# Eight more wide products from stage 12 on, and one multiplication for each diagonal product

### What is the reference?

```python
# 32 fields, batch 512, 64 numbers a field; 496 pairs (i < j), a 64x64 matrix K for each
e  = stack([tbl_f[ids[:, f]] for f in range(32)], axis=1)   # 512 x 32 x 64
kp = einsum('bpj,ipj->bpi', e[:, ROW], kernel)
z  = sum(kp * e[:, COL], axis=-1)                           # 512 x 496
h  = concatenate([z, dense_ctx], axis=1)                    # 512 x 512
h  = maximum(h @ W_top1 + b_top1, 0)
h  = maximum(h @ W_top2 + b_top2, 0)                        # 512 x 256
y  = h @ W_top3
```

### Which lines change?

From stage 12 on a second group of wide products takes the fields of stages 6 and 7, so a stage there has four wide products in place of two; 112 pairs are wide, not 80, and with the 16 dense columns they fill the last chunk of z, which holds no tiles any more. The row sums are turned by transposes into `f_ps` ahead of the first layer, and copied by ScalarE into chunk 3 of z; the first layer takes the chunks in the order 0, 1, 3, 2. For each stage ScalarE copies one half of `e_pair` into `e_diag`, so that both halves of a diagonal product lie in one 128 x 512 tile and one VectorE instruction multiplies it. The second of the two one-hot buffers lies in product buffers 4 to 7. `z_rows` is not set to zero any more.

```diff
-WIDE_K = (4, 5)
-WIDE_FROM = 6
-WIDE_COLS = len(WIDE_K) * P
-WIDE_PAIRS = (STAGES - WIDE_FROM) * 4 * len(WIDE_K)
+WIDE_GROUPS = ((4, 6), (6, 12))
+WIDE_K = (4, 5, 6, 7)
+WIDE_COLS = 2 * P
+WIDES = [(l, g) for l in range(STAGES) for g, (_, first) in enumerate(WIDE_GROUPS) if l >= first]
+WIDE_PAIRS = 8 * len(WIDES)
+
+K_ORDER = (0, 1, 3, 2)
...
-        stage = [("block", l, k) for k in range(l) if l < WIDE_FROM or k not in WIDE_K]
-        if l >= WIDE_FROM:
-            stage.insert(0, ("wide", l, 0))
-            stage.insert(l // 2, ("wide", l, 1))
+        groups = [g for g, (_, first) in enumerate(WIDE_GROUPS) if l >= first]
+        stage = [("block", l, k) for k in range(l) if all(k // 2 != WIDE_GROUPS[g][0] // 2 for g in groups)]
+        for n, (q, g) in enumerate([(q, g) for q in (0, 1) for g in groups]):
+            stage.insert(n * (l // (2 * len(groups))), ("wide", l, q, g))
...
+        one_hot = [of.bitcast(BF16).rearrange("p (c n) -> p c n", c=SMALL_C) for of in
+                   (early[:, one_hot_at:], prod[:, PROD_BUFS - 4:, :].rearrange("p m n -> p (m n)"))]
...
                     nc.scalar.copy(e_pair[:, l, :], f_ps[:]).then_inc(e_made, 1)
+                    act.wait_ge(e_made, l + 1)
+                    if l >= 4:
+                        act.wait_ge(mults_made, mults_by[order.index(("diagonal", l // 2 * 2 - 3))])
+                    half = slice(D, P) if l % 2 == 0 else slice(0, D)
+                    nc.scalar.copy(e_diag[half, l // 2 % 2, :], e_pair[half, l, :]).then_inc(e_diag_made, 1)
                 if i - WIDE_LAG in wide_no:
                     row_sums(i - WIDE_LAG)
+                if i == len(order):
+                    act.wait_ge(z_rows_turned, 1)
+                    nc.scalar.copy(z_sb[:, KC1 - 1, :], f_ps[:]).then_inc(z_rows_copied, 1)
...
-                    nc.vector.tensor_tensor(to[D:P, 0:B], ps[D:P, 0:B], e_pair[D:P, l - 1, :],
-                                            ALU.mult).then_inc(mults_made, 1)
-                    nc.vector.tensor_tensor(to[0:D, 0:B], ps[0:D, B:2 * B], e_pair[0:D, l, :],
+                    dve.wait_ge(e_diag_made, l + 1)
+                    nc.vector.tensor_tensor(to[:, 0:B], ps[:, 0:B], e_diag[:, l // 2 % 2, :],
                                             ALU.mult).then_inc(mults_made, 1)
...
-                    last = nc.tensor.matmul(ps[0:D, B:2 * B], k_diag[D:P, n, :], e_pair[D:P, l, :],
+                    last = nc.tensor.matmul(ps[0:D, 0:B], k_diag[D:P, n, :], e_pair[D:P, l, :],
...
             def turn_rows():
                 pe.wait_ge(row_sums_made, len(wides))
                 pe.wait_ge(dense_in, 16)
+                pe.wait_ge(e_made, STAGES)
                 for t in range(BT):
-                    last = nc.tensor.matmul(z_ps[:, t * P:(t + 1) * P], z_rows[:, t, :], ident[:],
-                                            start=False, stop=True, skip_group_check=True)
+                    last = nc.tensor.transpose(f_ps[:, t * P:(t + 1) * P], z_rows[:, t, :], ident[:])
...
                 if i == len(order):
-                    h1_sums((0, 1), (0, 1, 2))
+                    turn_rows()
+                    h1_sums((0, 1), K_ORDER[:2])
...
-            turn_rows()
-            h1_sums((2, 3), (0, 1, 2))
-            h1_sums((0, 1, 2, 3), (3,))
+            h1_sums((2, 3), K_ORDER[:2])
+            h1_sums((0, 1, 2, 3), K_ORDER[2:3])
+            h1_sums((0, 1, 2, 3), K_ORDER[3:])
```

More of the change, by code:

```diff
@@ L57 @@
 TILES_CHUNK = 64
-TILES_LAST = TILES - (KC1 - 1) * TILES_CHUNK
+assert TILES == (KC1 - 1) * TILES_CHUNK and WIDE_PAIRS + DENSE == P
 LAG = 2
@@ L98, in z_place, with wide_pair @@
     return chunk, 32 * (at % STRIPS) + 2 * (at // STRIPS) + h
[L101 to L108, removed]
+def wide_pair(l, g, c, p):
+    return (WIDES.index((l, g)) * 2 + c) * 4 + p
 def z_layout():
@@ L128, in z_layout @@
     last = P * (KC1 - 1)
-    for l in range(WIDE_FROM, STAGES):
+    for l, g in WIDES:
         for c in (0, 1):
-            for p in range(2 * len(WIDE_K)):
-                rows[last + wide_row(wide_pair(l, c, p))] = pair_of(2 * WIDE_K[0] + p, 2 * l + c)[0]
+            for p in range(4):
+                rows[last + wide_pair(l, g, c, p)] = pair_of(2 * WIDE_GROUPS[g][0] + p, 2 * l + c)[0]
     for i in range(DENSE):
-        rows[last + wide_row(WIDE_PAIRS + i)] = PAIRS + i
+        rows[last + WIDE_PAIRS + i] = PAIRS + i
     return rows
@@ L148, in build @@
     product_no = {i: n for n, i in enumerate(products)}
[L150 to L154, removed]
+    mults_by = {i: n + 1 for n, i in enumerate(products)}
     step_of_tile = [i for i in products for _ in range(tiles_of(order[i]))]
@@ L162, in build @@
         groups_after.setdefault(step_of_tile[GROUP * (g + 1) - 1] + LAG, []).append(g)
-    chunk_ends = [min(TILES_CHUNK * (c + 1), TILES) // GROUP for c in range(KC1)]
+    chunk_ends = [TILES_CHUNK * (c + 1) // GROUP for c in range(KC1 - 1)]
     wides = [i for i in products if order[i][0] == "wide"]
@@ L184, in build @@
         e_pair = sb("e_pair", [P, STAGES, B])
+        e_diag = sb("e_diag", [P, 2, B])
         prod = sb("prod", [P, PROD_BUFS, 2 * B])
@@ L194, in build @@
         one_hot_at = low_at + ONE_HOT_BUFS * B
-        early = sb("early", [P, one_hot_at + ONE_HOT_BUFS * SMALL_C * B])
+        early = sb("early", [P, one_hot_at + SMALL_C * B])
         ids_all = early[:, 0:n_small * B].bitcast(I16).rearrange("p (s n) -> p s n", s=n_small)
@@ L199, in build @@
         low = early[:, low_at:one_hot_at].bitcast(BF16).rearrange("p (s n) -> p s n", s=ONE_HOT_BUFS)
-        one_hot = early[:, one_hot_at:].bitcast(BF16).rearrange("p (s c n) -> p s c n", s=ONE_HOT_BUFS, c=SMALL_C)
+        one_hot = [of.bitcast(BF16).rearrange("p (c n) -> p c n", c=SMALL_C) for of in
+                   (early[:, one_hot_at:], prod[:, PROD_BUFS - 4:, :].rearrange("p m n -> p (m n)"))]
         z_sb = early[:, 0:KC1 * B].rearrange("p (c b) -> p c b", c=KC1)
@@ L234, in build @@
         e_made = sem("e_made")
+        e_diag_made = sem("e_diag_made")
         forms_made = sem("forms_made")
@@ L237, in build @@
         sums_made = sem("sums_made")
-        z_rows_zero = sem("z_rows_zero")
         row_sums_made = sem("row_sums_made")
         z_rows_turned = sem("z_rows_turned")
+        z_rows_copied = sem("z_rows_copied")
         z_copied = sem("z_copied")
@@ L290, in _ @@
             sp.dma_start(early[:, rows_at:rows_at + 2 * H2], b2_w3.broadcast_to([P, 2 * H2])).then_inc(weights_in, 16)
-            sp.wait_ge(z_rows_zero, 1)
-            first = wide_row(WIDE_PAIRS)
-            sp.dma_start(z_rows[:, :, first:first + DENSE], dense.rearrange("p (t n) -> p t n", t=BT)).then_inc(dense_in, 16)
+            sp.dma_start(z_rows[:, :, WIDE_PAIRS:], dense.rearrange("p (t n) -> p t n", t=BT)).then_inc(dense_in, 16)
             sp.wait_ge(y_made, BT)
@@ L324, in _ @@
             act.dma_start(row_no[0:SMALL_P, :], row_numbers).then_inc(row_no_in, 16)
-            groups_left = list(range(KC1))
+            groups_left = list(range(KC1 - 1))
             def row_sums(i):
-                _, l, q = order[i]
+                _, l, q, g = order[i]
                 act.wait_ge(mults_made, mults_by[i])
-                if wide_no[i] == 0:
-                    act.wait_ge(z_rows_zero, 1)
                 rows = prod[:, product_no[i] % PROD_BUFS, :].rearrange("p (c j n d) -> p c j n d", c=2, j=2, d=D)
@@ L334, in row_sums @@
                     for j in (0, 1):
-                        for p in range(2 * len(WIDE_K)):
-                            at = wide_row(wide_pair(l, c, p))
+                        for p in range(4):
+                            at = wide_pair(l, g, c, p)
                             last = nc.scalar.activation(rows[:, c, j, p, :], rows[:, c, j, p, :], ACT.Copy,
@@ L353, in _ @@
                         kc = groups_left.pop(0)
[L354 to L357, removed]
+                        act.wait_ge(sums_made, g + 1)
                         if kc == 0:
@@ L367, in _ @@
         def _(dve):
-            nc.vector.memset(z_rows[:], 0.0).then_inc(z_rows_zero, 1)
             nc.vector.memset(select[:], 0.0).then_inc(select_made, 1)
@@ L382, in one_hots @@
                 for c in range(SMALL_C):
-                    nc.vector.tensor_scalar(one_hot[0:SMALL_P, m, c, :], ids_all[0:SMALL_P, s, :],
+                    nc.vector.tensor_scalar(one_hot[m][0:SMALL_P, c, :], ids_all[0:SMALL_P, s, :],
                                             row_no[0:SMALL_P, c:c + 1], None, ALU.is_equal).then_inc(one_hots_made, 1)
@@ L394, in product @@
                 dve.wait_ge(forms_made, n + 1)
+                if n == PROD_BUFS - 4:
+                    dve.wait_ge(one_hots_used, ONE_HOT_BUFS)
                 if n >= PROD_BUFS:
@@ L401, in product @@
                 if step[0] == "wide":
-                    q = step[2]
-                    other = kept[:, 2 * q:2 * q + 2, :, :, :].rearrange("p j s f d -> p j (s f d)").unsqueeze(1)
```

(23 more changed lines are left out.)

### What does the profiler show before the change?

One profiled execution on the slowest core, in us unless ns is written; L12 is line 12 of the kernel. 1 busy time (PEld: TensorE's weight loads), 2 busy tenths in 40 slices (PEclk: granted clock), 3 DMA queues, 4 the chain that ended last, 5 costly groups with the idle time before them and its releaser, 6 DMA issues.

```text
span 237.2 us, 3852 instructions
## 1 busy us (share of the span) xinstructions
PE 220.6 (93%) x1276; PEld 88.7 (37%) x1276; DVE 172.5 (73%) x184; ACT 91.6 (39%) x663; POOL 103.5 (44%) x110
## 2 busy tenths in 40 slices
PE   0688989899899999999999999999999999999995
PEld 0145432333443444234433333443324343334474
DVE  1799555588787978698687897788697988860043
ACT  2001010000899586835567156347063450700010
POOL 1788777777777777777777740000000000000000
PEclk9999999999999999999999999999999999999999
DMA  6999998111111111111111110000000000000000
GB/s 165 268 359 397 404 379 254 32 28 24 28 32 27 23 32 28 27 26 29 28 27 26 28 25 3 0 0 3 0 1 0 3 0 0 0 3 0 0 0 0
DMA packets 8954, 16.04 MB, mean 68 GB/s; under 512 B 3066, under 2 KB 3706, under 8 KB 8936
## 3 DMA queue, kind: packets, MB, share of 16 engines
q1 hardware_dynamic: 5334, 12.32, 15.5%
q0 software_dynamic: 3328, 3.41, 6.8%
q10 hardware_dynamic: 274, 0.07, 0.2%
HBM read 15.80 MB, written 0.00 MB: 67 GB/s over the span
## 4 chain that ended last, share of the span: by engine, by line
PE 65%; POOL 17%; issue 9%; DVE 5%; DMA 3%; DVEq 0%
PE slot L487 28%; PE z_ps L516 18%; POOL gathered L316 10%; POOL kept L316 7%; PE slot L496 6%; PE slot L528 6%; DVE prod L410 3%; PE slot L560 3%; DMA ids_sb<-ids 2%; PE slot L501 2%; PE f_ps L474 1%; DMA gathered<-tbl,ids_sb 1%; PE z_ps L537 0%; DVE prod L405 0%; DVE prod L417 0%
## 5 line engine op out<-in xcount | busy, mean ns | idle before, releaser
L410 DVE TENSOR_TENSOR prod<-slot,e_pair 128x1024 f32<-128x1024 f32 x100 | 117.0, 1216 | 33.8 <-PE slot L487 32.6
L487 PE MATMUL slot<-e_pair,k_sb 64*128 64x512 f32 x400 | 100.7, 615 | 0.1
L316 POOL DMA_INDIRECT gathered<-tbl,ids_sb x88 | 85.8, 975 | 30.8 <-issue 26.5
L337 ACT ACTIVATE prod<-prod 128x64 f32<-128x64 f32 x320 | 76.7, 242 | 56.8 <-DVE prod L405 56.6
L337 ACT ACTIVATION_READ_ACCUMULATOR prod<-prod 128x1 f32 x320 | 60.2, 188 | 0.0
L487 PEld LDWEIGHTS slot<-e_pair,k_sb 64*128 64x128 f32 x400 | 34.4, 186 | 49.0 <-DVE prod L410 20.3
L516 PE MATMUL z_ps<-prod,select 128*32 128x512 f32 x416 | 50.0, 598 | 1.2 <-DVE prod L410 1.2
L348 ACT COPY e_pair<-f_ps 128x512 f32<-128x512 f32 x16 | 9.2, 577 | 50.3 <-PE f_ps L456 25.3
L456 PE MATMUL f_ps<-early 125*64 125x512 bf16 x144 | 18.6, 416 | 8.9 <-DVE early L383 7.9
L405 DVE TENSOR_TENSOR prod<-slot,kept 128x1024 f32<-128x1024 f32 x20 | 24.3, 1213 | 3.0 <-PE slot L496 3.0
L516 PEld LDWEIGHTS z_ps<-prod,select 128*32 128x32 f32 x416 | 10.8, 109 | 35.8 <-DVE prod L410 18.1
(11 more groups left out here) (29 smaller groups left out, 60.4 us busy)
## 6 DMA issues: line engine op xcount, KB each, us to landing
early<-tbl SPq DMA_DIRECT2D x6, 240.0 KB
gathered<-tbl,ids_sb POOLq DMA_INDIRECT x88, 2.4
early<-w SPq DMA_DIRECT2D x1, 1024.0 KB, 7.5
k_sb<-k_pairs SPq DMA_DIRECT2D x1, 960.0 KB, 22.3
k_sb<-k_pairs SPq DMA_DIRECT2D x1, 896.0 KB
k_sb<-k_pairs SPq DMA_DIRECT2D x1, 832.0 KB, 18.9
early<-small_ids SPq DMA_DIRECT2D x3, 256.0 KB
k_sb<-k_pairs SPq DMA_DIRECT2D x2, 384.0 KB, 8.4
```

Source lines behind the costliest of these rows:

```text
L316: nc.gpsimd.indirect_dma_start(to[:, t, f, :], None, tables[field], bass.IndirectOffsetOnAxis(ap=ids_sb[:, t, field:field + 1], axis=0),). ...
L337: last = nc.scalar.activation(rows[:, c, j, p, :], rows[:, c, j, p, :], ACT.Copy, accum_out=z_rows[:, 2 * q + j, at:at + 1])
L410: nc.vector.tensor_tensor(to.rearrange("p (f b) -> p f b", f=2), ps[:].rearrange("p (f b) -> p f b", f=2), other, ALU.mult).then_inc(mults ...
L487: last = nc.tensor.matmul(ps[:, f * B:(f + 1) * B], k_sb[rows, n, :], e_pair[rows, l, :], start=True, stop=True)
```

### How long did it take before?

| | |
|---|---|
| median of 3 runs | 239.42 us (239.41 to 239.68) |
| profiled execution, its own time | 239.32 us |
| its span in the profile | 237.2 us |
| TensorE (PE) matmul busy | 220.6 us, 93% |
| VectorE (DVE) busy | 172.5 us, 73% |
| ScalarE (ACT) busy | 91.6 us, 39% |
| GpSimd (POOL) busy | 103.5 us, 44% |
| chain that ended last | PE 65%, POOL 17%, issue 9%, DVE 5%, DMA 3% |

### What did the forecast say?

The prediction took TensorE as setting the time from about 60 us on, and summed 239.4 - 3.8 (select matmuls) - 0.5 (row turn) + 0.4 (VectorE bursts) = 235.5 us, with a range of 234.3 to 237.6.

### Faster or slower?

Faster: a run takes 1.5% less time than it did.

The changed kernel takes 235.75 us (median of four runs, 235.06 to 236.77) against 239.45 us before: a ratio of 0.9848, 95% interval 0.9828 to 0.9869, so 3.7 us less. The profiled execution took 235.74 us with a span of 233.6 us, 3.6 us shorter than before.

The account below looks back on a forecast made before the run.

Parts of the forecast that it names:

- TensorE sets the time from about 60 us on: Whole kernel from about 60 us: TensorE is the pacer, busy 20.00 us of the stretch from 180 to 200 us.
- Two groups of select matmuls fewer, 3.8 us: TensorE: 32 pairs need no select matmuls, 208 tiles become 192; two groups at 1.85 to 1.92 us, 3.8 us less.
- The 1.07 us that the forecast gave to a wide form waiting for VectorE: TensorE from stage 12: wide form 0.86 us unhindered, about 1.07 waiting for VectorE, against 0.96 per block; difference counted zero.
- Row sums turned by transposes, 0.5 us: Turning the row sums: four transposes at 0.59 us replace matmuls at 1.09 us, so 0.5 us less.
- The second multiplication of a diagonal is slack on VectorE, so dropping it gains nothing: Diagonal products: VectorE does each once, not twice; called slack, not on the path, with no gain counted.
- 0.4 us for bursts in which VectorE falls behind: Wide products without sums between them, three accumulator slots: VectorE falls behind in bursts; 0.4 us added.
- ScalarE is close to full but it fits: Stages 12 to 15: row sums 63 us plus copies, some 68 us of ScalarE in about 73 us of TensorE's work.
- The forecast's strongest rival: In-order ScalarE late with e_pair or product buffers: 1.5 us at three borders and before turned rows, 241 us; slower 0.07.

### Why the total came out as predicted although two steps were wrong

The main cause of the measured 3.7 us is two gains of about the same size. One is that VectorE multiplies each diagonal product once: this part alone took the kernel from 239.31 to 237.57 us, 1.7 us. The other is the wide pairs with the new row turn: the change without the diagonal part took it to 237.54, 1.8 us. The forecast of 235.5 was within 0.3 us of 235.75, but by two errors that cancelled.

- **TensorE sets the time from about 60 us on.** That held nearly (in the profiled execution of the changed kernel the chain follows GpSimd's gathers until 71.81 us, though TensorE had run out of other work only 0.1 us before that turn began), with a reservation that the forecast passed over: TensorE counted as busy for the whole of a stretch also while it waited for VectorE to empty accumulator slots. With VectorE's work halved from stage 12 on, stages 12 to 15 of the kernel before ran 2.5 us faster although TensorE had been shown busy for 76.78 us of 77.25.
- **Two groups of select matmuls fewer, 3.8 us.** Right as a price of the work: with VectorE's work halved in both kernels the stretch shrinks by 3.93 us. A wide form costs what a block's forms cost, 0.86 us when nothing holds it. The 1.07 us that the forecast gave to a wide form waiting for VectorE was misread: the first form behind sums takes 1.06 with VectorE's work halved too, and one that VectorE holds takes 1.13 or 1.14.
- **Row sums turned by transposes, 0.5 us.** Right: 1.09 us became 0.59, and the tail's chain shrank by 0.50.
- **The second multiplication of a diagonal is slack on VectorE, so dropping it gains nothing.** Wrong, and this is one of the failed steps. VectorE was not busy all the time (73% of the span) and the forecast put the gain at nothing, but at the diagonals of stages 7, 9 and 13 TensorE was waiting for slots; there 0.34, 0.72 and 0.50 us came off TensorE's chain, 1.56 together. At stage 11 a group of sums comes one product later, VectorE catches up in it, and nothing came off. (At stage 7 sums follow as well, but VectorE was idle for 1.26 us until they had freed the diagonal's product buffer, so that pause was lost.) One multiplication on 128 partitions takes as long as one on 64 (0.68 against 0.68 and 0.69 us), so merging two halves saved VectorE a whole one. For chained VectorE operations the Trainium skill, page "VectorE: DVE Perf Modes", section "Rules for kernel authors", has the rule "Minimize op *count*, not sems". The same page of the Trainium skill, section "The TRN2 errata — SBUF-src ops pay a fixed extra latency per instruction", gives for a 32-bit tensor_tensor addition (N+151)/0.96 ns, 691 ns measured at 512 elements. The trace's multiplications agree with 0.68 to 0.69 us, on 64 partitions and on 128.
- **0.4 us for bursts in which VectorE falls behind.** The step that was mis-sized. Of the 3.93 us that the stretch of stages 12 to 15 could have lost, it lost 1.78 at equal diagonals (77.25 to 75.47, with the diagonals multiplied in halves before and after): 2.2 us were given back, not 0.4. The mechanism was the right one and its size was not. Most of it is VectorE's pace, at least 1.3 us when the largest figure for ScalarE's part below, 0.9, is taken off. Products go through VectorE back to back every 1.13 us, and through TensorE in 0.86 to 1.06; the sums, in which TensorE asks nothing of VectorE, are its time to catch up. Fewer groups of sums mean six forms in a row where there had often been four or five; of six the fifth takes 1.0 to 1.13 us and the sixth VectorE's 1.13, and six in a row lose 0.42 to 0.65 us to VectorE where four lose 0.06 and five 0.16 to 0.17. The pauses that are left are not used in full either: four times in stages 12 to 15 of the changed kernel VectorE stood idle for about 1.0 us until sums had freed a product buffer, and in the kernel before it never did there. What these four waits cost TensorE is not shown, as no run has more product buffers.
- **ScalarE is close to full but it fits.** True but for one place. It was busy 65.96 of 74.97 us in stages 12 to 15, and 18.04 of 20 from 180 to 200, against 8.34 before; and it works in order. Between stages 12 and 13 the copy of the next e_pair stood behind 3.9 us of row sums and TensorE waited. Leaving out three quarters of the row sums from stage 12 on took 0.88 us from the stretch, all at that border; turning the fields two products sooner, with all work kept, took 0.67 at the border and 0.80 in all. The forecast's strongest rival was that ScalarE hands over the next stage's fields late, 1.5 us at each of three stage borders and as much ahead of the turned rows. It was real at one border, with 0.7 to 0.9 us; at the others and ahead of the turned rows no gap showed. This 0.9 and VectorE's pace overlap: halving VectorE's work also brings the row sums forward and shortens that border, so their shares of the 2.2 us cannot be added up exactly.

In the two profiled executions: 0.79 us came ahead of stage 12 (1.06 from two diagonals, less about 0.3 because in that execution the turn in stage 7, which waited for its gather, ended at 72.51 and not at 72.23), 2.28 us in stages 12 to 15 (0.50 of it the diagonal of stage 13), and 0.50 us from the row turn, 3.57 of the 3.6 us by which the span shrank. That the forecast came so near is luck: 1.6 to 1.7 us of gain that it put at nothing stood against 1.8 us of waits that it did not count.

### What carries over to other kernels?

Where two engines hand tiles to each other through a few slots, a busy share of 73% on the second engine does not show slack, nor does one of 100% on the first show that it never waits: ask how many products stand in a row between two pieces of the first engine's other work, and what the pace of the slower engine is within that row. Work taken out of such a pause pays only what the following row does not wait for (here about half), and a shorter operation on the second engine pays, up to its whole length, wherever the first one is out of slots. When long work is put on an in-order engine, find the short copy behind it that another engine waits for, and place that copy ahead.

### What did the runs show of the hardware?

- Back-to-back VectorE multiplications of 128 x 1024 with one operand in PSUM last 1.20 to 1.23 us each, yet they start 1.13 to 1.14 us apart (at 103.61 and 104.75 in the kernel before, for one): duration overstates the pace by some 8%.
- Sixteen ScalarE row sums of 64 elements, each with its accumulator read, take 3.9 us: one starts every 0.24 us, and much of the 0.19 us read stands under the next one. With 3.9 us a product ScalarE just keeps up with four wide products a stage. The Trainium skill, page "ScalarE: Activation LUTs", section "What ACT_TABLE_LOAD costs", gives 186 ns + 0.833 ns an element for an activation with immediate scale and bias; the row sums pass neither, and an estimate from it is 239 ns for 64 elements, 3.8 us for sixteen. The trace agrees with 242 ns and 3.9 us.
- A turn of 128 x 512 32-bit numbers by four transposes takes 0.59 us; the same by four matmuls against the identity takes 1.09, in twice the instructions.
